# Gated linear attention on one Trainium2 core: the recurrence in 64 steps of 512 tokens with products scanned in place in PSUM, and its preparation in halves

### Which function is being tuned?

```python
# D=128, H=4 heads, HK=16 key lanes, HV=32 value lanes
q = (x @ Wq).reshape(B, S, H, HK) * HK ** (-0.5)
k = (x @ Wk).reshape(B, S, H, HK)
v = (x @ Wv).reshape(B, S, H, HV)
g = (x @ Wg).reshape(B, S, H, HV)
gk = jax.nn.log_sigmoid(x @ Wgk1 @ Wgk2 + bgk2) / 16.0
def step(h, inp):
    q_t, k_t, v_t, gk_t = inp
    h = jnp.exp(gk_t)[..., None] * h + k_t[..., None] * v_t[..., None, :]
    o_t = jnp.einsum('bhk,bhkv->bhv', q_t, h)
    return (h, o_t)
_, o = jax.lax.scan(step, h0, xs)          # over the 32 tokens of a sequence
o = (o - mu) * jax.lax.rsqrt(var + 1e-5)   # per head
return (o * jax.nn.silu(g)).reshape(B, S, 128) @ Wo
```

### What does the change do?

The recurrence goes through 64 steps of 512 columns (16 units x 4 groups) in place of 16 steps of 2,048. In a step VectorE multiplies the V bank by K and writes the product back into the same PSUM bank, and a scan of 512 columns reads it there; the product of the next step stands ahead of each scan. GpSimd multiplies all 512 columns of a step by Q; VectorE's part of that goes. `HS` and `QH` have four buffers of 512 columns. TensorE makes V for a step and the sum of the step three before it, in turn. The loops are unrolled. The last copy out of `acc` goes in four parts. In the preparation every pass goes in two halves of 1,024 columns; the gate is projected first and needs only three of the seven loads; K and Q come between the passes that make the decay.

```diff
--- before.py
+++ after.py
@@ -1446,7 +1446,6 @@
 
     NH, HK, HV, VI = 4, 16, 32, 16
     VB = 4
-    SPLIT = 1536
     with Stage(nc, name) as st:
         OV = st.sb("OV", [P, T])
         WO = st.sb("WO", [P, P])
@@ -1468,88 +1467,103 @@
                 U = sg.sb("U", [P, T])
                 pA = sg.ps("pA", [P, T])
                 pB = sg.ps("pB", [P, T])
...
+                halves = [slice(h * HALF, (h + 1) * HALF) for h in range(2)]
                 with nc.Block() as block:
                     @block.sync
                     def _(sp):
-                        for tile, src in ((WK, w["Wk"]), (WQ, w["Wq"]), (W1, w["Wgk1"]), (W2, w["Wgk2"]),
-                                          (WO, w["Wo"]), (WG, w["Wg"])):
+                        for tile, src in ((W1, w["Wgk1"]), (W2, w["Wgk2"])):
+                            sp.dma_start(tile[:, :], src).then_inc(mid_loaded, 16)
+                        sp.dma_start(B[:, 0:1], w["bgk2"]).then_inc(mid_loaded, 16)
+                        for tile, src in ((WK, w["Wk"]), (WQ, w["Wq"]), (WO, w["Wo"]), (WG, w["Wg"])):
                             sp.dma_start(tile[:, :], src).then_inc(loaded, 16)
-                        sp.dma_start(B[:, 0:1], w["bgk2"]).then_inc(loaded, 16)
 
                     @block.tensor
                     def _(pe):
-                        pe.wait_ge(loaded, 112)
-
-                        def project(out, lhsT, rhs, done):
-                            for g in range(GROUPS):
+                        def project(out, lhsT, rhs, h, done):
+                            for g in (2 * h, 2 * h + 1):
                                 s = slice(g * GROUP, (g + 1) * GROUP)
                                 mm = pe.matmul(out[:, s], lhsT[:, :], rhs[:, s], start=True, stop=True)
                             mm.then_inc(done, 1)
 
-                        project(pA, WK, XT, kq_made)
-                        project(pB, WQ, XT, kq_made)
-                        pe.wait_ge(kq_read, 2)
-                        project(pB[0:16, :], W1, XT, mid_made)
-                        pe.wait_ge(mid_read, 1)
-                        project(pA, W2, MID, z_made)
+                        pe.wait_ge(mid_loaded, 48)
+                        for h in range(2):
+                            project(pB[0:16, :], W1, XT, h, mid_made)
+                        for h in range(2):
+                            pe.wait_ge(mid_read, h + 1)
+                            project(pA, W2, MID, h, z_made)
+                        pe.wait_ge(loaded, 64)
+                        for h in range(2):
+                            project(pB, WK, XT, h, k_made)
+                        for h in range(2):
+                            pe.wait_ge(z_read, h + 1)
+                            project(pA, WQ, XT, h, q_made)
 
                     @block.scalar
                     def _(act):
                         a = nc.scalar
-                        act.wait_ge(kq_made, 1)
-                        a.activation(K[:, :], pA[:, :], ACT.Copy).then_inc(kq_read, 1)
-                        act.wait_ge(kq_made, 2)
-                        a.activation(Q[:, :], pB[:, :], ACT.Copy, scale=HK ** -0.5).then_inc(kq_read, 1)
-                        act.wait_ge(mid_made, 1)
-                        a.activation(MID[:, :], pB[0:16, :], ACT.Copy).then_inc(mid_read, 1)
-
-                        act.wait_ge(z_made, 1)
+                        for h, s in enumerate(halves):
+                            act.wait_ge(mid_made, h + 1)
+                            a.activation(MID[:, s], pB[0:16, s], ACT.Copy).then_inc(mid_read, 1)
                         act.wait_ge(neg_made, 1)
-                        a.activation(R[:, :], pA[:, :], ACT.Relu, scale=-1.0, bias=B[:, 1:2])
-                        a.activation(A[:, :], pA[:, :], ACT.Abs, bias=B[:, 0:1]).then_inc(act_chain, 1)
-                        act.wait_ge(act_chain, 1)
-                        a.activation(A[:, :], A[:, :], ACT.Exp, scale=-1.0).then_inc(e_made, 1)
-                        act.wait_ge(u_made, 1)
-                        a.activation(OV[:, :], U[:, :], ACT.Ln).then_inc(ln_made, 1)
-                        act.wait_ge(sp_made, 1)
-                        a.activation(DEC[:, :], R[:, :], ACT.Exp, scale=-1.0 / 16.0).then_inc(dec_made, 1)
+                        for h, s in enumerate(halves):
+                            act.wait_ge(z_made, h + 1)
+                            a.activation(R[:, s], pA[:, s], ACT.Relu, scale=-1.0, bias=B[:, 1:2])
+                            a.activation(A[:, s], pA[:, s], ACT.Abs, bias=B[:, 0:1]).then_inc(z_read, 1)
+                            act.wait_ge(z_read, h + 1)
+                            a.activation(A[:, s], A[:, s], ACT.Exp, scale=-1.0).then_inc(e_made, 1)
+                        for h, s in enumerate(halves):
+                            act.wait_ge(k_made, h + 1)
+                            a.activation(K[:, s], pB[:, s], ACT.Copy)
+                        for h, s in enumerate(halves):
+                            act.wait_ge(u_made, h + 1)
+                            a.activation(OV[:, s], U[:, s], ACT.Ln).then_inc(ln_made, 1)
+                        for h, s in enumerate(halves):
+                            act.wait_ge(q_made, h + 1)
+                            a.activation(Q[:, s], pA[:, s], ACT.Copy, scale=HK ** -0.5)
+                        for h, s in enumerate(halves):
+                            act.wait_ge(sp_made, h + 1)
+                            a.activation(DEC[:, s], R[:, s], ACT.Exp, scale=-1.0 / 16.0).then_inc(dec_made, 1)
 
                     @block.vector
                     def _(dve):
                         v = nc.vector
-                        link = Chain(dve, chain)
-                        dve.wait_ge(loaded, 112)
+                        dve.wait_ge(mid_loaded, 48)
                         v.tensor_scalar(B[:, 1:2], B[:, 0:1], -1.0, None, ALU.mult).then_inc(neg_made, 1)
-                        dve.wait_ge(e_made, 1)
-                        v.tensor_scalar(U[:, :], A[:, :], 1.0, None, ALU.add).then_inc(u_made, 1)
-                        dve.wait_ge(u_made, 1)
-
-                        link(v.scalar_tensor_tensor(A[:, :], U[:, :], 1.0, A[:, :], ALU.subtract, ALU.subtract))
-                        link(v.tensor_tensor(R[:, :], R[:, :], A[:, :], ALU.subtract))
-                        dve.wait_ge(ln_made, 1)
-                        v.tensor_tensor(R[:, :], R[:, :], OV[:, :], ALU.add).then_inc(sp_made, 1)
-                        dve.wait_ge(dec_made, 1)
+                        for h, s in enumerate(halves):
+                            dve.wait_ge(e_made, h + 1)
+                            v.tensor_scalar(U[:, s], A[:, s], 1.0, None, ALU.add).then_inc(u_made, 1)
+                            dve.wait_ge(u_made, h + 1)
+
+                            v.scalar_tensor_tensor(A[:, s], U[:, s], 1.0, A[:, s], ALU.subtract,
+                                                   ALU.subtract).then_inc(error_made, 1)
+                            dve.wait_ge(error_made, 2 * h + 1)
+                            v.tensor_tensor(R[:, s], R[:, s], A[:, s], ALU.subtract).then_inc(error_made, 1)
+                        for h, s in enumerate(halves):
+                            dve.wait_ge(ln_made, h + 1)
+                            dve.wait_ge(error_made, 2 * h + 2)
+                            v.tensor_tensor(R[:, s], R[:, s], OV[:, s], ALU.add).then_inc(sp_made, 1)
+                        dve.wait_ge(dec_made, 2)
                         v.memset(DEC[:, 0:T:L], 0.0)
 
             with Stage(nc, name + "s") as ss:
                 W = ss.sb("W", [P, VB, 2 * P])
                 zeros = ss.sb("zeros", [P, GROUP], BF16)
-                KV = ss.sb("KV", [P, T])
-                HS = ss.sb("HS", [P, 2, T])
-                QH = ss.sb("QH", [P, 2, T])
+                HS = ss.sb("HS", [P, 4, GROUP])
+                QH = ss.sb("QH", [P, 4, GROUP])
                 pv = [ss.ps(f"pv{g}", [P, GROUP]) for g in range(GROUPS)]
                 acc = ss.ps("acc", [P, GROUPS, GROUP])
...
+                STEPS, LAG = VI * GROUPS, 3
+
+                def place(s):
+                    return s // GROUPS, s % GROUPS, slice(s % GROUPS * GROUP, (s % GROUPS + 1) * GROUP)
+
                 with nc.Block() as block:
                     @block.sync
                     def _(sp):
-                        for j in range(VB):
-                            sp.dma_start(W[:, j, :], w["units"][j]).then_inc(w_loaded[j], 16)
-                        with sp.Fori(1, VI // VB) as i:
-                            for j in range(VB):
-                                sp.wait_ge(summed, i * VB + (j + (3 - VB)))
-                                sp.dma_start(W[:, j, :], w["units"][bass.ds(i * VB + j, 1)]
-                                             .rearrange("u p n -> p (u n)")).then_inc(w_loaded[j], 16)
+                        for u in range(VI):
+                            if u >= VB:
```

(116 more changed lines are left out.)

### What did one profiled run look like?

How to read it: one execution, slowest core, us unless ns; L and a number is a source line. 1 busy time by engine, 2 the same in 40 slices (tenths; PEclk the granted TensorE clock), 3 DMA queues, 4 the chain that set the end, 5 groups by cost and what they waited for, 6 DMA issues and landing times. The chain is left out here.

```text
span 3353.5 us, 29110 instructions
## 1 busy us (share of the span) xinstructions
PE 2531.6 (75%) x8891; PEld 1513.4 (45%) x8891; DVE 2400.1 (72%) x3486; ACT 1309.0 (39%) x1993; POOL 1326.5 (40%) x792
## 2 busy tenths in 40 slices
PE   0677868766786872999757979489998679868599
PEld 0223323322232331666534737367776457623366
DVE  4599799759979987455546475658888558759556
ACT  0544344344435431222253343247775347520222
POOL 1189669717975981111123416110000310014256
PEclk9889879877997985999878989779999879979799
DMA  4054144205514420556300000021210021000021
GB/s 130 8 126 114 32 99 114 57 8 116 109 43 94 109 70 11 136 134 142 72 20 7 20 6 0 4 78 70 76 57 28 4 71 70 17 11 14 10 80 63
DMA packets 86713, 203.71 MB, mean 61 GB/s; under 512 B 12832, under 2 KB 25200, under 8 KB 78032
## 3 DMA queue, kind: packets, MB, share of 16 engines
q1 hardware_dynamic: 86064, 201.02, 23.5%
q0 software_dynamic: 512, 1.05, 0.1%
HBM read 199.15 MB, written 2.88 MB: 60 GB/s over the span
## 5 line engine op out<-in xcount | busy, mean ns | idle before, releaser
L529 DVE TENSOR_TENSOR m1x_HS<-m1x_R,m1x_HS 128x512 fp32r<-128x512 f32 x256 | 175.8, 692 | 69.1 <-ACT m1x_HS L497 64.7
L490 ACT ACTIVATE m1x_R<-m1x_ph,m1s_W 128x512 f32<-128x512 f32 x256 | 176.4, 689 | 107.0 <-PE m1x_ph L305 106.3
L1295 POOL TENSOR_TENSOR t2x_KM<-t2x_KT,t2x_HM 128x2048 f32<-128x2048 f32 x8 | 28.8, 3604 | 430.8 <-ACT t2x_KT L1368 415.2
L1635 POOL TENSOR_TENSOR t3xs_QH<-t3xs_HS,t3xa_Q 128x1536 f32<-128x1536 f32 x16 | 62.1, 3880 | 346.4 <-DVE t3xs_HS L1621 346.4
L826 DVE TENSOR_TENSOR m0x_T<-m0x_S,m0x_pb 128x512 f32<-128x512 f32 x128 | 88.1, 689 | 131.0 <-PE m0x_pb L305 130.8
L1987 PE MATMUL t0x1fs_acc<-t0x1fs_HC,g_ident 128*128 128x512 f32 x256 | 134.5, 658 | 37.9 <-POOL t0x1fs_HC L2068 37.8
L1987 PE MATMUL t0x0fs_acc<-t0x0fs_HC,g_ident 128*128 128x512 f32 x256 | 133.2, 651 | 38.1 <-POOL t0x0fs_HC L2068 38.0
L812 ACT ACTIVATE m0x_S<-m0x_pa 128x512 f32<-128x512 f32 x128 | 76.5, 598 | 214.0 <-PE m0x_pa L305 214.0
L1987 PE MATMUL t0x1bs_acc<-t0x1bs_HC,g_ident 128*128 128x512 f32 x256 | 132.9, 651 | 35.5 <-POOL t0x1bs_HC L2068 35.3
L1987 PE MATMUL t0x0bs_acc<-t0x0bs_HC,g_ident 128*128 128x512 f32 x256 | 132.9, 651 | 35.3 <-POOL t0x0bs_HC L2068 35.2
L2068 POOL TENSOR_TENSOR t0x0bs_HC<-t0x0bs_HS,t0x0bs_CB 128x1024 f32<-128x1024 f32 x64 | 150.2, 2409 | 8.5 <-DMA t0x0bs_CB<-t0x0b_bc_rows 3.8
(11 more groups left out here) (889 smaller groups left out, 7543.5 us busy)
## 6 DMA issues: line engine op xcount, KB each, us to landing
m0x_GS<-m_gate_rows SPq DMA_DIRECT2D x64, 512.0 KB, 6.5
t0x0fs_CB<-t0x0f_bc_rows SPq DMA_DIRECT2D x32, 512.0 KB, 6.3
t0x0bs_CB<-t0x0b_bc_rows SPq DMA_DIRECT2D x32, 512.0 KB, 6.5
t0x1fs_CB<-t0x1f_bc_rows SPq DMA_DIRECT2D x32, 512.0 KB, 6.4
t0x1bs_CB<-t0x1b_bc_rows SPq DMA_DIRECT2D x32, 512.0 KB, 6.8
m1x_GS<-m_gate_rows SPq DMA_DIRECT2D x16, 1024.0 KB, 4.7
m1s_W<-in_L_w SPq DMA_DIRECT2D x16, 514.0 KB, 3.3
m2x_GS<-m_gate_rows SPq DMA_DIRECT2D x8, 1024.0 KB, 4.6
```

The costliest lines, as they stand in the source:

```text
L490: a.activation(R[:, s % 4, :], ph[s % 4][:, :], ACT.Relu, bias=W[:, e % RAW, weights.cut + c:weights.cut + c + 1]).then_inc(relu_ready, 1)
L529: v.tensor_tensor(HS[:, s % 4, 1, :], R[:, s % 4, :], HS[:, s % 4, 0, :].bitcast(F32), ALU.subtract).then_inc(low_made, 1)
L1295: nc.gpsimd.tensor_tensor(KM[:, i % 2, :, :], keys, spread(HM[:, :], W), ALU.mult).then_inc(km_made, 1)
L1635: nc.gpsimd.tensor_tensor(QH[:, j % 2, 0:SPLIT], HS[:, j % 2, 0:SPLIT], Q[:, 0:SPLIT], ALU.mult).then_inc(qh_pool, 1)
```

### How long did it take before?

| what | value |
| --- | --- |
| median of three executions | 3358.24 us |
| the profiled execution, its span | 3355.26 us, 3353.5 us |
| 2980 to 3123 us: busy PE, DVE, POOL | 115.4, 124.0, 62.1 us of 143; granted clock 0.95 |
| 2935 to 2980 us: busy PE, DVE, ACT | 22.9, 10.7, 19.0 us of 45; granted clock 0.68 |
| GpSimd's Q product, 1,536 columns | 3.88 us |
| ScalarE's table load, three in the preparation | 1.28 us each |
| first V product of the recurrence starts | 2977.16 us |

### What was predicted before the run?

VectorE was taken to bound the recurrence. Savings of 11 us there, 7.5 at the end and 16 in the preparation sum to 34.5 us, all on the path, giving 3324 us, taken as 3325, range 3313 to 3339.

### What happened to the run time?

Change in run time: -1.4%.

The changed kernel takes 3312.89 us (median of four executions, 3305.72 to 3316.47) where the kernel before takes 3358.22 us (median of four, one more than at the prediction): a ratio of 0.9862, with a 95% interval of 0.9845 to 0.9879, or 45.3 us less. The profiled execution took 3305.72 us, with a span of 3303.9 us.

A forecast was written before the change was run, and what follows sets the result against it.

The forecast's parts named there:

- The preparation, forecast at -16 us: Stage before the recurrence: gate starts 1.9 us sooner, behind about 8 us, then ScalarE is full for 17.3; decay ready 16 us sooner.
- The end, forecast at -7.5 us: Last scan to last copy: 11.2 us becomes 3.5, from 1.3 for GpSimd, about 1.1 for a matmul, 0.6 for a quarter copy.
- The recurrence, forecast at -11 us: First product to last scan: 136.4 us becomes 123.5, saving 13, less about 2 for a slow clock at the start.
- the price of a step: VectorE in the recurrence: product 0.69 us, scan 1.21 and gaps of some 0.03 make 1.93 us, 64 steps 123.5.
- the slow clock at the start: Start of the recurrence: a slow clock was to take back about 2 us of the 13 us saved.
- TensorE keeps up, narrowly: In the recurrence TensorE needs four records, 1.7 to 1.8 us a step at full clock, within the 1.93 us step.
- The strongest way to a slower kernel: TensorE granted half its clock in the recurrence: step 3.5 us, 64 of them 224, kernel about 3425 us; chance of slower 0.04.
- the milder risk: In the recurrence, product written to PSUM and scan beside a busier GpSimd cost 0.2 us a step, giving 3338 us.

### Why was the prediction right in its direction, and 12 us short in its size?

**The main cause.** The kernel got 45.3 us faster because the layer that was changed got shorter by 46.9 us: the recurrence by 23.5, its preparation by 15.5, its end by 7.9. The recurrence's part is 9.9 us in which VectorE no longer waits, most of it for V from TensorE, 7.9 us by which its neighbouring instructions overlap more, and 5.7 us of recorded work, since GpSimd took VectorE's 11.1 us of Q product while the finer scans and products cost 5.4 more. All of it depends on the product staying in PSUM: with the product written to SBUF and everything else of the change kept, the kernel took 3356.7 us, as much as before, because each scan of 512 columns took 1.93 us in place of 1.21 beside GpSimd's product.

**The preparation, forecast at -16 us: right.** The argument was that ScalarE, once the gate is there, is busy for the same 17.3 us whether K and Q are ahead of it or in its waits. Its lines show 2936.74 to 2954.82, 18.1 us, with K and Q between. (The items named for the 17.3, seven activations at 1.9 us and three table loads at 1.28, add to 17.1.) The first projection started 1.8 us sooner after the first load's issue (forecast 1.9), and the gate 8.4 us behind it in place of 22.9 (forecast 8). With the old preparation put back alone the part took 45.2 us again, against 29.3 and 29.7, and the layer 14.3 to 14.7 us more; the whole kernel took 3319.5 us, 6.6 to 9.7 more by the medians, which executions of the changed kernel that differ by 11 us can't settle.

**The end, forecast at -7.5 us: right.** It is 3.3 us in place of 11.2, since GpSimd's last product is of 512 columns (1.27 us), one matmul of 512 columns stands behind it, and the last copy is a quarter.

**The recurrence, forecast at -11 us: wrong in size, and the whole of the miss.** The step that failed is the price of a step, put at 0.69 + 1.21 us for product and scan and a gap of 0.03, together 1.93 us, 64 of them 123.5 us. It added recorded lengths. An instruction that does not depend on its neighbour starts about 0.09 us before the end of the neighbour's record, twice in a step, so a step took 1.746 us and the 64 of them 112.9. The lengths themselves were right (121.6 us recorded, 121.6 taken). The overlap of 9.7 us and the 1.9 us of gaps that were not there make up 11.6 of the 12.6 us; the rest is the slow clock at the start, put at 2 us, where VectorE waited 1.0. The trace before had the sign of it: four products in a row stood as 2.47 us, which is 0.59 us from one start to the next, not 0.69. With each product put directly ahead of its own scan the step took 1.846 us, and the recurrence 5.4 us more, so the product one step ahead is worth that much and the rest of the overlap comes by itself. One thing was right without being argued: the 136.4 us from which the forecast took the new steps held 3.4 us of waits, in two units, that came with a pause and then a slow clock of TensorE, and steps priced at full clock took these as gone.

**TensorE keeps up, narrowly: right.** With a quarter of its work left out of the step (the sum over 256 of 512 columns) the step went from 1.746 to 1.708 us only. VectorE's 0.59 + 1.13 us set it. The strongest way to a slower kernel, TensorE at half its clock, did not happen: the granted clock in the steady part was 1.00 of full speed, 2.4 GHz, with TensorE busy for 108 of 110 us:

```profile
2962.00:3072.00 110.00, 107.97 (x247) 41.43 (x245) 110.00 (x126) 0.60 (x1) 79.19 (x63) 1.00 0.05 15
```

(This line is of the changed kernel: stretch, its length, busy us of PE, PEld, DVE, ACT and POOL, granted clock, share and GB/s of DMA.)

**GpSimd beside the scan: the milder risk was named, but its condition was not seen.** The forecast allowed 0.2 us a step for a busier GpSimd and gave no reason why it should be there or not. The kernel before showed both cases. Its first scan ran beside an idle GpSimd, the next beside the tail of a Q product:

```profile
2980.66 4.42 DVE L1621 TENSOR_TENSOR_SCAN t3xs_HS<-t3xa_DEC,t3xs_KV 128x2048 f32<-128x2048 f32 x1
...
2985.24 3.87 POOL L1635 TENSOR_TENSOR t3xs_QH<-t3xs_HS,t3xa_Q 128x1536 f32<-128x1536 f32 x1 [276.19 <-DVE t3xs_HS L1621]
2985.73 2.47 DVE L1618 TENSOR_TENSOR t3xs_KV<-t3xa_K,t3xs_pv 128x512 f32<-128x512 f32 x4
2988.33 5.07 DVE L1621 TENSOR_TENSOR_SCAN t3xs_HS<-t3xa_DEC,t3xs_KV 128x2048 f32<-128x2048 f32 x1
```

GpSimd was busy until 2989.11, 0.78 us into the second scan, which took 0.65 us longer. The scan of the change reads PSUM for one of its inputs and pays nothing. The Trainium skill, "SBUF — State Buffer", section "Who interferes with whom", says the same: a VectorE instruction with two SBUF inputs contends with a GpSimd instruction that reads SBUF, and one with at most one SBUF input, outside the two-port modes, does not. These traces agree on both sides: 1.93 against 1.21 us for a scan of 512 columns beside the same GpSimd product.

**Why moving Q's product alone would have been no gain.** In the kernel before, with all of Q's product on GpSimd and nothing else changed, the kernel took 10 us more (3366.6 us), although VectorE lost 11.1 us of work: GpSimd's product grew over the next scan (5.22 us on average in place of 4.62), V came later, and the end grew. The parts of this change do not add: in the changed kernel GpSimd's product costs the scans nothing, since they read PSUM. What finer steps and PSUM would each bring alone was not tried.

### What carries over to other kernels?

Price a chain of short VectorE instructions by the distance between their starts, read where two of the kind follow each other in the timeline, and not by their recorded lengths; at 512 columns that was about 0.1 us of each, 9.7 us in a stretch of 112.9. Before work is given to GpSimd beside VectorE, count the SBUF inputs of the VectorE instructions that will run next to it: a result kept in PSUM for the next instruction was worth 47 us here, and without it the rest of the change together gained nothing that the times show. Look in the timeline for pauses of TensorE and for the granted clock behind them: two such places cost VectorE 3.4 us before. And where a wide pass has short ones behind it, look at the end of the stage: cutting the last step to a quarter gave 7.9 us by itself.

### What did the runs show of the hardware?

- A scan costs 1.21 us for 512 columns and 4.42 for 2,048 alone, so 2.09 us per 1,000 columns, and the same from PSUM or SBUF (1.22); a product costs 0.66 to 0.70 us for 512.
- Beside GpSimd, a scan with two SBUF inputs is lengthened by nearly the time for which the two lie over each other: 0.65 us for 0.78, 0.77 for 0.91, 0.72 for 0.85 and 1.80 for 1.94. A scan with one input in PSUM is not: 1.21 to 1.22 us with GpSimd busy or idle.
- GpSimd's product took 1.27 us for 512 columns and 4.52 for 2,048, which makes 3.44 us for 1,536 by a straight line between them; in the kernel before it took 3.88, with VectorE's own Q product (two SBUF inputs, 0.69 us) started just ahead of it. That GpSimd was the one held there fits, but was not tried by itself.
- A scan that depends on the product in front of it starts 0.71 us behind it where the product goes to PSUM, and 0.80 to 0.82 in the kernel before, where it goes to SBUF; independent neighbours start at 0.59 us.
- After 5.93 us of idle TensorE the granted clock was 0.50 of full speed, 1.2 GHz, from 2989 to 2992 us, and after 2.49 us of idle again 0.50 from 3008 to 3011; with TensorE busy for 108 of 110 us it was 1.00, 2.4 GHz.
